# Nine moves in the order of work of a conditioned transformer block: deviations, conditioning, turns, scaling, a load of x

### What is the reference?

```python
# layer 0, with inputs = x and q = cond_2048[1]
block_repr = inputs.reshape(B, n_blocks, block_size, H).sum(axis=2)
keys = jnp.einsum('bnh,kh->bnk', block_repr, Wk)
keys = keys / rms * rms_weight
attn = jax.nn.softmax(jnp.einsum('bnh,h->bn', keys, q), axis=-1)
attended = jnp.einsum('bn,bnh->bh', attn, block_repr)
x1 = inputs + jnp.einsum('bsh,kh->bsk', attended, Wo)
x = x + ((x1 - mu) / jnp.sqrt(var + EPS) * ln_gamma + ln_beta)
# layer 1
ada = (timestep_embed @ ada_w + ada_b)[:, None, :]
shift1, scale1, gate1, shift2, scale2, gate2 = jnp.split(ada, 6, axis=-1)
qkv = ((_ln(x) * (1.0 + scale1) + shift1) @ qkv_w + qkv_b).reshape(Bc, Tc, 3, H, DH)
attn = jax.nn.softmax(jnp.einsum('bthd,bshd->bhts', q, k) * scale, axis=-1)
attn_out = jnp.einsum('bhts,bshd->bthd', attn, v).reshape(Bc, Tc, INNER) @ out_w + out_b
x = x + gate1 * attn_out
h = jax.nn.gelu((_ln(x) * (1.0 + scale2) + shift2) @ ffn_w1 + ffn_b1, approximate=False)
x = x + gate2 * (h @ ffn_w2 + ffn_b2)
x = x + layer1  # the outer residual
```

### What was edited?

Nine moves; no operation is added or left out.

1. The low parts of Q, pieces 1 to 3, stand behind the last two deviations on GpSimd, not ahead of them.
2. On TensorE, the fourth step of the conditioning part 0 stands behind the broadcast projection.
3. ScalarE copies part 0 behind the high parts of K, not ahead of them.
4. The three normalised tiles of x on ScalarE stand ahead of the copy of the fourth conditioning row; parts 4 and 5 have other banks, and the waits for them have other places.
5. Part 2 is parted around the transposes of x as two, one and one steps, in place of two and two.
6. The turns of the probabilities of heads 7 and 11 stand behind the second output tile (Y) of the clump, not behind its last V.
7. For head 63 the last reciprocal and the turns stand behind the first two Y tiles, which come ahead of V in the last clump, not behind the first two V.
8. The scaling of batch 1 on ScalarE stands behind Q of head 1, not behind the scores of head 0.
9. The load of x of batch 0 for the residual is issued ahead of the reload of xT at head 55, not behind it.

```diff
-    _next = clump_tiles(_n)[1][:2] if clump(_n) else (("K", _n + 1), ("Q", _n + 1))
+    _next = clump_tiles(_n)[0][:2] if _n == NH - 1 else clump_tiles(_n)[1][:2] if clump(_n) else (("K", _n + 1), ("Q", _n + 1))
-    _late = ("V", 0, 0, 1) if _n == 1 else clump_tiles(_n)[1][3] if _n in (7, 11) else _next[1]
+    _late = ("V", 0, 0, 1) if _n == 1 else clump_tiles(_n)[0][1] if _n in (7, 11) else _next[1]
...
-put_norm(1, [("Q", 0)] * 4, ("S", 0, 3), [("S", 1, 3)] * 2 + [("Q", 2)] * 2, [("S", 2, 3)] * 4, (0, 1, 2))
+put_norm(1, [("Q", 0)] * 4, ("Q", 1), [("S", 1, 3)] * 2 + [("Q", 2)] * 2, [("S", 2, 3)] * 4, (0, 1, 2))
...
-        ada_bank = [ps_s[:, 3, :], ps_m[:, 0, :], ps_s[:, 0, :], ps_m[:, 1, :], ps_m[:, 0, :], ps_s[:, 1, :]]
+        ada_bank = [ps_s[:, 3, :], ps_m[:, 0, :], ps_s[:, 0, :], ps_m[:, 1, :], ps_s[:, 1, :], ps_s[:, 3, :]]
...
                 nxt = n + 1
+                if n == NH - 9:
+                    sp.wait_ge(raw_free, 4 * G)
+                    load_x_back(0)
                 if h == 3 and SLOTS <= nxt < NH:
...
-                if n == NH - 9:
-                    sp.wait_ge(raw_free, 4 * G)
-                    load_x_back(0)
...
             half_inverse_std(1)
-            first_lows(MQ, range(1, 4))
             half_inverse_std(2)
             half_inverse_std(3)
+            first_lows(MQ, range(1, 4))
             add_proj(1)
...
-            keep_ada(0)
             for mat in (MK, MQ):
                 act.wait_ge(first_loaded[mat], 16)
+                if mat == MQ:
+                    keep_ada(0)
...
-            for i in range(2):
+            for i in range(3):
                 first_hat(i)
             keep_ada(3)
-            first_hat(2)
...
-            ada_part(0).then_inc(ada_psum, 1)
+            ada_part(0, 0, 3)
             pe.wait_ge(att_ready, 1)
...
             last.then_inc(proj_bc, 1)
+            ada_part(0, 3, 4).then_inc(ada_psum, 1)
...
             ada_turn(0)
+            pe.wait_ge(x_new, 2)
             ada_part(4).then_inc(ada_psum, 1)
...
-                pe.wait_ge(x_new, TT)
                 ada_part(2, 0, 2)
                 pe.wait_ge(ada_cols_sb, 1)
-                pe.wait_ge(ada_rows_sb, 4)
                 for i in range(TT):
+                    if i == 2:
+                        ada_part(2, 2, 3)
...
-                ada_part(2, 2, 4).then_inc(gate_psum, 1)
+                ada_part(2, 3, 4).then_inc(gate_psum, 1)
...
+                    pe.wait_ge(x_new, TT)
                     ada_part(5).then_inc(gate_psum, 1)
...
-                    if n == 0 and t < 2:
-                        pe.wait_ge(gates_sb, t + 1)
+                    if n == 0 and t == 0:
+                        pe.wait_ge(gates_sb, 1)
+                    if n == 0 and t == 1:
+                        pe.wait_ge(ada_rows_sb, 4)
...
+                    if n == 0 and t == 3:
+                        pe.wait_ge(gates_sb, 2)
```

### Where does the old version spend its time?

How to read it: one execution, slowest core, us unless ns; L and a number is a source line. 1 busy time by engine, 2 the same in 40 slices (tenths; PEclk the granted TensorE clock), 3 DMA queues, 4 the chain that set the end, 5 groups by cost and what they waited for, 6 DMA issues and landing times.

```text
span 1488.3 us, 18000 instructions
## 1 busy us (share of the span) xinstructions
PE 1462.6 (98%) x6431; PEld 1188.0 (80%) x6431; DVE 822.1 (55%) x1470; ACT 631.8 (42%) x1270; POOL 864.7 (58%) x897
## 2 busy tenths in 40 slices
PE   7999999999999999999999999999999999999998
PEld 4478788888888888888888888878878888888886
DVE  3678575646455473645547374578653276542225
ACT  2356565625345263534526354443635122422221
POOL 1989885868455286846528684663766465542300
PEclk9999999999999999999999999999999999999999
DMA  9566646567464556746455674737571424151002
GB/s 358 200 161 201 196 149 199 181 233 240 144 198 133 178 161 208 221 146 199 126 186 167 201 227 150 227 104 249 162 212 59 126 72 156 56 185 57 0 0 57
DMA packets 211373, 241.28 MB, mean 162 GB/s; under 512 B 11556, under 2 KB 142716, under 8 KB 208724
## 3 DMA queue, kind: packets, MB, share of 16 engines
q1 hardware_dynamic: 174168, 172.81, 37.4%
q10 hardware_dynamic: 37116, 67.33, 14.1%
HBM read 151.98 MB, written 88.10 MB: 161 GB/s over the span
## 4 chain that ended last, share of the span: by engine, by line
PE 85%; POOL 6%; DVE 3%; ACT 2%; DMA 2%; issue 2%; SPq 1%; ACTq 0%; DVEq 0%; POOLq 0%
PE ps_m L1391 61%; PE ps_s L1391 22%; POOL probT L811 2%; DMA acc<-in_x 1%; POOL prob L805 1%; DMA raw<-x_mid 1%; DVE stats L1133 1%; POOL W L709 1%; POOL W L686 1%; PE ps_m L1399 0%; PE ps_s L1336 0%; DVE prob L1270 0%; ACT prob L1019 0%; ACT ps_m L985 0%; PE ps_m L1329 0%
## 5 line engine op out<-in xcount | busy, mean ns | idle before, releaser
L811 POOL TENSOR_TENSOR probT<-probT 128x512 fp32r<-128x512 f32 x256 | 324.9, 1302 | 305.4 <-ACT probT L1039 304.8
L1391 PE MATMUL ps_m<-xT,W 128*128 128x512 f32 x1536 | 359.0, 389 | 0.2 <-DVE xT L1216 0.2
L1391 PEld LDWEIGHTS ps_m<-xT,W 128*128 128x128 f32 x1536 | 288.2, 188 | 61.2 <-DVE xT L1216 1.5
L967 ACT ACTIVATE QK<-ps_m,cols 128x512 fp32r<-128x512 f32 x128 | 87.8, 692 | 268.6 <-PE ps_m L1391 268.5
L1019 ACT ACTIVATE prob<-ps_s,neg_max 128x512 f32<-128x512 f32 x256 | 172.8, 689 | 46.3 <-DVE neg_max L1260 36.0
L1391 PE MATMUL ps_s<-QK 128*128 128x512 f32 x768 | 186.2, 391 | 2.9 <-DVE QK L1218 2.9
L805 POOL TENSOR_SCALAR prob<-prob,row_inv 128x512 f32<-128x512 f32 x256 | 174.8, 704 | 23.3 <-DVE row_inv L1265 22.5
L1391 PE MATMUL ps_m<-probT,V 128*128 128x512 f32 x768 | 185.7, 390 | 1.7 <-POOL probT L811 1.7
L1270 DVE STREAM_TRANSPOSE prob<-prob 128x512 f32<-128x512 f32 x256 | 166.1, 687 | 25.6 <-POOL prob L805 24.5
L1391 PE MATMUL ps_m<-W,O 128*128 128x512 f32 x768 | 177.9, 390 | 1.7 <-DVE acc L1256 1.7
L1218 DVE SCALAR_TENSOR_TENSOR QK<-ps_m,cols,QK 128x512 fp32r<-128x512 f32 x128 | 95.4, 747 | 152.2 <-ACT QK L967 152.1
(11 more groups left out here) (151 smaller groups left out, 1374.4 us busy)
## 6 DMA issues: line engine op xcount, KB each, us to landing
p_mid<-prob SPq DMA_DIRECT2D x256, 256.0 KB, 5.7
probT<-p_mid ACTq DMA_DIRECT2D x256, 256.0 KB, 4.1
xT<-xT_mid SPq DMA_DIRECT2D x48, 512.0 KB, 7.1
raw<-in_L_cond_qkv_w SPq DMA_DIRECT2D x12, 1024.0 KB, 7.7
xT_mid<-xT SPq DMA_DIRECT2D x4, 2048.0 KB, 9.4
raw_w<-in_L_cond_ffn_w SPq DMA_DIRECT2D x8, 1024.0 KB, 8.4
raw<-in_L_cond_ffn_w SPq DMA_DIRECT2D x7, 1024.0 KB, 10.3
acc<-in_x SPq DMA_DIRECT2D x4, 1024.0 KB, 11.9
```

What stands on the lines that cost most here:

```text
L811: nc.gpsimd.tensor_tensor(low, f(low), f(probT[:, HI, j, :]), ALU.subtract).then_inc(c_lo, 1)
L967: nc.scalar.activation(dst, bank, ACT.Identity, bias=bias).then_inc(hi_done, 1)
L1391: last = mm(out_ap, stationary(a, k), moving(c, k), start=(k == 0 and n == 0), stop=(k == last_k - 1 and n == len(PAIRS) - 1))
```

### How long did it take before?

| what | value |
|---|---|
| median of three runs | 1490.26 us |
| the profiled execution, time / span | 1489.99 us / 1488.3 us |
| TensorE busy, matmuls | 1462.6 us (98%) |
| VectorE, ScalarE, GpSimd busy | 822.1, 631.8, 864.7 us |
| granted TensorE clock, mean | 0.998 |
| TensorE busy in 40 to 60 us / 80 to 100 us | 17.73 / 18.97 us |
| TensorE busy in 100 to 150 us | 49.91 us |

### Faster or slower?

New time over old: 0.9936, so faster.

The changed kernel takes 1480.75 us (median of six runs, 1479.66 to 1482.95) against 1490.17 us (six runs, 1489.96 to 1491.19) of the kernel before: a ratio of 0.9936, 95% interval 0.9924 to 0.9947 (7.9 to 11.3 us).

A forecast was written before the change was run, and what follows sets the result against it. TensorE, busy in 98% of the span, was taken to bound the kernel; 2.4 + 1.7 + 1.6 + 1.7 = 7.4 us, a little less for new waits, gave 1483.3 us, range 1480.8 to 1486.6 us.

The forecast's parts named there:

- the scores of head 1: Opening: scaling of batch 1 behind Q of head 1 ends their waits for ScalarE, 0.45 and 0.58 us.
- turns of heads 7 and 11: Ahead of the first output sums: moving them should end two waits for acc, 1.7 us together.
- load of x of batch 0: At 979 us: loading x of batch 0 ahead takes away a wait of 1.63 us.
- last reciprocal of head 63: Behind the first output tile: GpSimd splits FFN weights earlier, low parts of head 61 in time, 1.7 us in three waits.
- the opening: Up to the transposes of x: 1.4 us of 2.27 us idle come back; with head 1's scores, 2.4 us.
- TensorE bounds the kernel: Whole kernel: TensorE busy in 98% of the span; a move pays at most the wait it shortens.
- the strongest way to a slower kernel: xT reload and low parts of x: TensorE waits some 5 us, opening gives nothing, 1495 us; chance of slower 0.03.
- the late ones: Waits behind the opening: acc 1.7 us, x of batch 0 1.6 us, low parts of head 61 1.7 us.
- new waits: Whole kernel: a little is taken off the 7.4 us sum for small new waits of TensorE.
- the three low parts of Q: Opening: 3.71 us on GpSimd ahead of the deviations delay the first normalised x; TensorE idles 2.27 us before the transposes.

### Why the direction was right and the size too small

The main cause of the 9.4 us is that TensorE lost its waits at six places, and from the start of one product to the start of the next these had cost 10.7 us: 3.9 us in the first 85 us (ahead of the transposes of the first x, and at the scores of head 1) and 6.8 us in four stretches later (output sums behind heads 7 and 11, scores of head 56, product of head 61). With the three late moves alone (turns of heads 7 and 11, load of x of batch 0, last reciprocal of head 63) the four late stretches were 6.8 us shorter, and the kernel took 1485.12 us beside 1491.99 us. With two of the opening's moves alone (low parts of Q, scaling of batch 1) the opening was 3.8 us shorter, and the kernel took 1487.69 us beside 1492.0 us. Together that is the whole: the 10.7 us lie inside the interval of the measured gain, 7.9 to 11.3 us.

Right: that TensorE bounds the kernel and a move pays only where one of its waits ends. The turns of heads 7 and 11, the load of x of batch 0 and the last reciprocal of head 63 were run together, but each of the waits lies where only one of them acts, and all of them went. With them GpSimd began the low parts of head 61 3.8 us ahead of TensorE's product of them, in place of 1.4 us. The reload of xT behind the load of x and the turns ahead of the low parts of x, named as the strongest way to a slower kernel, made TensorE wait nowhere.

Wrong: the price of a wait, which is the step that failed. The forecast summed the idle times that the rows print, 5.0 us for the late ones and 1.0 us for the scores of head 1; from start to start they cost 6.8 and 1.6 us. The product of head 61 before the change shows why:

```profile
1111.82 0.93 PE L1391 MATMUL ps_m<-probT,V 128*128 128x512 f32 x3
1112.97 0.96 PE L1391 MATMUL ps_m<-probT,V 128*128 128x512 f32 x3 [0.22 <-POOL probT L811]
1114.65 0.96 PE L1391 MATMUL ps_m<-probT,V 128*128 128x512 f32 x3 [0.71 <-POOL probT L811]
1116.33 0.96 PE L1391 MATMUL ps_m<-probT,V 128*128 128x512 f32 x3 [0.72 <-POOL probT L811]
1117.13 5.62 PE L1391 MATMUL ps_s<-xT,W 128*128 128x512 f32 x24
```

From 1111.82 to 1117.13 us are 5.31 us; after the change the same twelve matmuls go from 1105.02 to 1107.74 us, 2.72 us. The loss was 2.59 us, where the three idle times sum to 1.65 us. Three matmuls that end in a wait take 0.96 us, while in a stream three take 0.68 us (2.72 / 4), so each such wait costs about 0.28 us on top of its idle time; that is 2.5 of the 2.59 us. The Trainium skill, TensorE: Matmul & The Clock Gate, section Step-by-step: what each phase is for, says that the drain of one matmul (its last results leaving the array) overlaps the fill of the next, so that only one that stands alone shows its drain; the rows agree in direction, with 0.28 us for each group of three matmuls.

Wrong: the opening, counted at 1.4 us up to the scores of head 0, where 2.31 us were measured. The forecast took 0.9 us off the 2.27 us of idle time for waits that would come back, and 1.0 us did come back, ahead of the first product of x. What the sum left out is the clock. Behind 2.27 us of idle time the granted clock was 0.50, its level of 1.2 GHz, from 55.8 to 59.2 us, and the 16 transposes took 3.55 us; with the idle time filled by two matmul steps that nobody reads they took 1.94 us at a clock of 1.00, the level of 2.4 GHz, and the scores of head 0 came 1.4 us earlier. The Trainium skill, TensorE: Matmul & The Clock Gate, section What's actually happening, says that the array runs at half its clock once it has been idle; this trace agrees in direction, 1.00 ahead of the idle time and 0.50 at its end. In the changed kernel no idle time stands there and the clock is 1.00 throughout the transposes.

Wrong in a smaller way: a little was taken off the sum for new waits, from 7.4 to 7.0 us. Behind 100 us the changed kernel's trace lists 0.6 us of waits. With the low parts of Q put back it lists 2.2 us, but some 1.8 us of them lie between 314 and 344 us, in a stretch that varies from trace to trace without the edits (last section).

Half right: that the three low parts of Q, 3.71 us on GpSimd, are what holds the opening up. Moved alone they shorten it by 2.53 us, but give 3.73 us back one head later, where ScalarE scales batch 1 ahead of K and Q of head 1 and the shift for it comes late: that kernel was slower, 1.0012 of the time before (1.0002 to 1.0021). With the scaling moved as well nothing is given back. And with all moves but this one the opening was only 0.69 us longer than with all nine: the other moves of the opening take most of the same wait away by another way; which of them does it is not shown. The forecast had counted the scaling as a wait of 1.0 us of its own; it is also what the earlier start would have run into.

What stays open is the last microsecond, since each stretch was read from one pair of traces. The changed trace starts its score product 1.18 us later than that of before, ahead of all edits; this is the clock of the first 30 us (last section). Where the load of x stands as before, the stretch around head 56 took 23.2 to 23.9 us in four traces, and the unchanged opening took 41.2 and 41.6 us up to the scores of head 0 in two. With the shortest of these the six places give 9.6 us and the late ones 6.1 us, still more than the 5.0 us forecast.

### What carries over to other kernels?

Price a wait of the bounding engine from the start of the instruction before it to the start of the one behind it, and compare with the same pieces where nothing waits; the printed idle time was the lower bound at each of these places. Read the granted clock right behind every idle time of TensorE, since the work there may pay for the gap a second time; and ahead of the first change of the clock that a trace records, go by the spacing of like matmuls and not by a printed 1.00. Before work is taken out of a chain, ask which later chain the same engine feeds: here the low parts moved alone made the kernel slower, and the scaling behind it had to move too.

### What did the runs show of the hardware that was not expected?

The first 30 us differ from run to run while the program there is the same: over seven traces the score product began between 29.89 and 31.07 us. The printed clock misleads there. From 20 to 25 us, first in the trace of the kernel before, then in that of the changed one:

```profile
20.00:25.00 5.00, 4.62 (x12) 2.22 (x13) 1.42 (x6) 0.00 (x0) 0.00 (x0) 1.00 1.05 380
```

```profile
20.00:25.00 5.00, 4.62 (x12) 2.19 (x12) 1.41 (x5) 0.00 (x0) 0.00 (x0) 0.50 1.05 387
```

TensorE does twelve matmuls in 4.62 us under a printed 1.00 and under 0.50 alike. The trace of the kernel before holds no record of the clock ahead of 25.11 us, and the view prints 1.00 where there is none. Its products of WkT with blocksT start every 0.85 us until shortly before that time and every 0.43 us behind it; in the changed trace they start every 0.85 us under a recorded 0.50. So before ran at the level of 1.2 GHz until 25.11 us. In the changed trace the clock rose at 13.86 us, fell at 17.28 us at the end of 1.39 us of idle time, and rose again at 27.52 us. The eight products, before and after:

```profile
21.99 5.15 PE L1329 MATMUL ps_m<-WkT,blocksT 128*32 128x512 f32 x8 [0.38 <-DVE blocksT L1082]
```

```profile
21.95 6.37 PE L1329 MATMUL ps_m<-WkT,blocksT 128*32 128x512 f32 x8 [0.38 <-DVE blocksT L1082]
```

In all seven traces the score product began the later, the later the clock had last risen to 1.00 ahead of it: 25.11, 25.70, 26.04, 26.50, 26.58, 26.74 and 27.52 us stand against 29.89, 30.21, 30.36, 30.55, 30.64, 30.76 and 31.07 us.

A second place moves too: from V behind head 15 to K of head 19 the seven traces lie between 54.73 and 57.02 us, whatever the edit. ScalarE issues four loads of probabilities there, and in the kernel with the late moves alone its queue was held for 4.33 us by them, with the exponentials of head 18 behind it:

```profile
336.24 4.33 ACTq L975 DMA_DIRECT2D probT<-p_mid  x4
340.67 0.69 ACT L1019 ACTIVATE prob<-ps_s,neg_max 128x512 f32<-128x512 f32 x1 [4.38 <-issue]
```

One head later four such issues take 1.8 us. Why the first four take longer is not shown. They take 3.9 to 4.9 us in all seven traces, and 4.0 us in the longest stretch as in the shortest, so they alone do not set its length. The two places vary by 1.2 and 2.3 us, about as much as the half width of the changed kernel's 95% interval (1.7 us), which is why single stretches of the trace told more than the times.
